# Two halves in the tail of a latent attention kernel: other orders on VectorE, ScalarE and TensorE

**Profiler page.** The page is one execution under the profiler, slowest core; times in us unless marked ns, Lnnn a source line. Parts: engine busy times, 40 slices in busy tenths (PEclk is TensorE's granted clock), DMA queues, the critical chain, the costliest instruction groups (busy, mean ns, idle before and its releaser), DMA issues.

```text
span 605.5 us, 7866 instructions
## 1 busy us (share of the span) xinstructions
PE 578.2 (95%) x2942; PEld 475.4 (79%) x2942; DVE 447.1 (74%) x496; ACT 391.0 (65%) x526; POOL 1.7 (0%) x7
## 2 busy tenths in 40 slices
PE   7999999999999999999999999999999997787896
PEld 4788888888888888888888888888888766555675
DVE  5787878778788888988888787878878748653442
ACT  6676776767677777777777776667767615661321
POOL 1000000000000000000000000000000000000000
PEclk9999999999999999999999999999999999997999
DMA  7668876776777787777876768576776700000100
GB/s 275 209 217 288 261 254 229 228 221 222 229 248 235 243 260 243 247 232 249 277 237 217 217 208 252 191 242 203 218 219 199 252 26 1 2 1 1 70 0 35
DMA packets 32949, 115.87 MB, mean 191 GB/s; under 512 B 4048, under 2 KB 4496, under 8 KB 32528
## 3 DMA queue, kind: packets, MB, share of 16 engines
q1 hardware_dynamic: 32336, 114.79, 59.3%
q10 hardware_dynamic: 576, 0.59, 0.3%
HBM read 114.84 MB, written 0.52 MB: 191 GB/s over the span
## 4 chain that ended last, share of the span: by engine, by line
PE 87%; DVE 6%; ACT 3%; DMA 2%; issue 1%; DVEq 0%; SPq 0%
PE ps L323 42%; PE ps L275 21%; PE ps L292 11%; PE ps L732 4%; PE ps L763 2%; PE ps L644 1%; PE ps L426 1%; DMA rawn<-in_ctxn 1%; DMA rawt<-in_ctxt 1%; PE ps L569 1%; ACT w L591 1%; DMA x_s<-in_x 1%; PE ps L618 1%; PE ps L479 1%; ACT zh L306 1%
## 5 line engine op out<-in xcount | busy, mean ns | idle before, releaser
L323 PE MATMUL ps<-nh,zl 128*128 128x512 f32 x392 | 145.4, 390 | 0.9 <-DVE zl L307 0.8
L323 PE MATMUL ps<-nh,zh 128*128 128x512 f32 x392 | 145.6, 391 | 0.0
L323 PE MATMUL ps<-nl,zh 128*128 128x512 f32 x392 | 145.0, 389 | 0.0
L307 DVE TENSOR_TENSOR zl<-zf,zh 128x1024 fp32r<-128x1024 f32 x49 | 60.1, 1226 | 86.0 <-ACT zh L306 86.0
L216 DVE TENSOR_TENSOR nl<-rawn,nh 128x1024 fp32r<-128x1024 f32 x98 | 116.2, 1219 | 2.9 <-ACT nh L213 2.4
L204 DVE TENSOR_TENSOR tl<-rawt,th 128x1024 fp32r<-128x1024 f32 x98 | 115.5, 1216 | 1.8 <-ACT th L199 1.6
L213 ACT ACTIVATE nh<-rawn 128x1024 fp32r<-128x1024 f32 x98 | 100.3, 1052 | 9.3 <-DMA rawn<-in_ctxn 8.9
L199 ACT ACTIVATE th<-rawt 128x1024 fp32r<-128x1024 f32 x98 | 98.6, 1053 | 4.6 <-DMA rawt<-in_ctxt 4.6
L302 ACT ACTIVATE zf<-ps 128x512 f32<-128x512 f32 x98 | 58.3, 597 | 64.3 <-PE ps L292 58.5
L323 PEld LDWEIGHTS ps<-nh,zl 128*128 128x128 f32 x392 | 73.4, 188 | 17.7 <-DVE zl L307 2.4
L323 PEld LDWEIGHTS ps<-nh,zh 128*128 128x128 f32 x392 | 73.5, 188 | 15.8 <-ACT zh L306 0.3
(11 more groups left out here) (151 smaller groups left out, 574.4 us busy)
## 6 DMA issues: line engine op xcount, KB each, us to landing
rawt<-in_ctxt SPq DMA_DIRECT2D x98, 512.0 KB, 4.7
rawn<-in_ctxn SPq DMA_DIRECT2D x98, 512.0 KB, 6.1
wst<-in_wg SPq DMA_DIRECT2D x4, 512.0 KB, 7.1
wst<-in_wu SPq DMA_DIRECT2D x4, 512.0 KB, 6.6
wds<-in_wd SPq DMA_DIRECT2D x4, 512.0 KB, 4.4
wv_s<-in_wvt SPq DMA_DIRECT2D x1, 1024.0 KB, 9.0
wq_s<-in_wq SPq DMA_DIRECT2D x1, 1024.0 KB, 7.2
wo_s<-in_wo SPq DMA_DIRECT2D x1, 1024.0 KB, 4.7
```

The lines of the kernel that those rows point to most:

```text
L307: ZL[b] = put("vector", lambda e: e.tensor_tensor(zl[b % 2][:], zf[:], zh[b % 2][:], ALU.subtract), [ZH[b]] + av, "zl")
L323: AV[b] = put("tensor", lambda e, z=z, n=n, i=i, j=j, r=r: e.matmul(bank(4 + r), z[:, j * T + r * P:j * T + r * P + P], n[:, j * D:(j + 1) ...
```

**Old kernel.**

| | before |
|---|---|
| median of 3 runs | 607.28 us |
| the profiled execution, its time | 607.27 us |
| its span in the trace | 605.5 us |
| PE busy | 578.2 us (95%) |
| DVE busy | 447.1 us (74%) |
| ACT busy | 391.0 us (65%) |
| PE busy in 540 to 550 us | 6.46 of 10 us, granted clock 0.83 |
| PE busy in 550 to 560 us | 7.87 of 10 us, granted clock 0.81 |

**Reference program.**

```python
def xattn(q, ctx):
    qp, kp, vp = q @ Wq.T + bq, ctx @ Wk.T + bk, ctx @ Wv.T + bv
    return sigmoid(qp @ kp.T / sqrt(128)) @ vp

def attn(x):
    c_kv = x @ W_kv_down                              # 256 x 128
    k_rope = rotary(c_kv @ W_k_rope)                  # 256 x 32, one for all heads
    k, v = heads(c_kv @ W_k_up), heads(c_kv @ W_v_up) # 16 heads of 32
    q, q_rope = heads(x @ W_q), rotary(x @ W_q_rope)
    s = (q @ k.T + q_rope @ k_rope.T) / 8             # per head, causal
    return softmax(s) @ v @ W_o

def ffn(x):
    onehot = one_hot(argmax(x @ gate_w.T), 8)
    g, u = x @ wg[e], x @ wu[e]                       # 8 experts of 128
    return sum over e of ((relu(g) ** 2 * u) * onehot[e]) @ wd[e]

x = x + xattn(layernorm(x), ctx)
x = x + attn(layernorm(x))
x = x + ffn(layernorm(x))
```

**Change tried.** The end of the stream gets another order of passes for the last block (`values`, for one half alone). The rotary step is split into its arithmetic (`turned`) and the two copies that spread it (`spread`), the query projection into four calls, the softmax sums into the reciprocals (`a_sums`), the spreading product (`a_spread`) and its copy (`a_spread_out`), the expert step into `square` and `inter`, the gate and up products into two calls. `experts_up` waits for the high and low parts of the norm (`HP[r][0]`) and not for the full copy, `a_scores(0)` waits for the first half's rotations alone. Some copies of PSUM change between VectorE and ScalarE. The banks of scores, transposes and experts are others. Every product and copy remains; only the query copies are of other sizes for the second group, four of 32x256 on each of the two engines in place of two of 32x512 on each.

```diff
@@ -313,17 +313,21 @@
         def values(b, js=range(4), rs=(0, 1), sig="av"):
             n_h, n_l = nh[b % 2], nl[b % 2]
             passes = [(zh[b % 2], n_h), (zl[b % 2], n_h), (zh[b % 2], n_l)]
-            for j in js:
-                turns = [(r, i) for i in ((0, 2, 1) if b else (0, 1, 2)) for r in rs] if j == 0 else \
-                    [(r, i) for r in rs for i in range(3)]
-                for r, i in turns:
-                    z, n = passes[i]
-                    nH, nL = Nh[b, j // 2], Nl[b, j // 2]
-                    wait = {0: [ZH[b], nH], 1: [ZL[b]], 2: [nL]}[i]
-                    AV[b] = put("tensor", lambda e, z=z, n=n, i=i, j=j, r=r: e.matmul(
-                        bank(4 + r), z[:, j * T + r * P:j * T + r * P + P], n[:, j * D:(j + 1) * D],
-                        start=(b == 0 and i == 0 and j == 0), stop=(b == NB - 1 and i == 2 and j == 3)),
-                        wait, sig if (j, r, i) == (3, rs[-1], 2) else None)
+            if len(rs) == 1 and js[0] == 0:
+                turns = [(j, rs[0], i) for i in (0, 2, 1) for j in js[:2]] + [(j, rs[0], i) for j in js[2:] for i in range(3)]
+            else:
+                turns = []
...
@@ -497,15 +501,18 @@
 
         ROT, KA, QA, VE = {}, {}, {}, {}
 
-        def rotate(which, r, bk, dst, mark):
+        def turned(which, r, bk, mark):
             n, k = half(r), 3 * which
             put("vector", lambda e: e.tensor_tensor(rt[:, k, n], bank(bk)[0:32, 0:P], cs_s[0:32, n], ALU.mult), [mark], "rt")
             m = put("vector", lambda e: e.tensor_tensor(rt[:, k + 1, n], bank(bk)[32:64, 0:P], cs_s[32:64, n], ALU.mult),
                     [], "rt")
-            m = put("vector", lambda e: e.tensor_tensor(rt[:, k + 2, n], rt[:, k, n], rt[:, k + 1, n], ALU.add), [m], "rt")
+            return put("vector", lambda e: e.tensor_tensor(rt[:, k + 2, n], rt[:, k, n], rt[:, k + 1, n], ALU.add), [m], "rt")
+
+        def spread(which, r, dst, mark):
+            n, k = half(r), 3 * which
             for u in range(2):
                 ROT[which, r] = put("vector", lambda e, u=u: e.tensor_copy(
-                    dst[64 * u + 32:64 * u + 64, :, n], rt[:, k + 2:k + 3, n].to_broadcast([32, 8, P])), [m], "ro")
+                    dst[64 * u + 32:64 * u + 64, :, n], rt[:, k + 2:k + 3, n].to_broadcast([32, 8, P])), [mark], "ro")
 
         def k_copies(r, bk):
             src = bank(bk).rearrange("p (t n) -> p t n", t=4)
@@ -513,46 +520,44 @@
                 KA[r] = put("scalar", lambda e, i=i: e.activation(
                     ka[64 * (i % 2):64 * (i % 2) + 32, i // 2::2, half(r)], src[32 * i:32 * i + 32], ACT.Copy), [KT[r]], "ka")
 
-        def q_copies(g, bk, mark):
-            src = bank(bk).rearrange("p (t n) -> p t n", t=2)
+        def q_copies(g, mark, src, slots):
             done = []
             for i in range(4):
-                d = qa[64 * (i % 2):64 * (i % 2) + 32, 4 * g + i // 2:4 * g + 4:2, :]
+                d, b = qa[64 * (i % 2):64 * (i % 2) + 32, slots(i), :], src[32 * i:32 * i + 32]
                 if i % 2:
-                    done.append(put("vector", lambda e, i=i, d=d: e.tensor_copy(d, src[32 * i:32 * i + 32]), [mark], "qav"))
+                    done.append(put("vector", lambda e, b=b, d=d: e.tensor_copy(d, b), [mark], "qav"))
                 else:
-                    done.append(put("scalar", lambda e, i=i, d=d: e.activation(d, src[32 * i:32 * i + 32], ACT.Copy),
-                                    [mark], "qaa"))
+                    done.append(put("scalar", lambda e, b=b, d=d: e.activation(d, b, ACT.Copy), [mark], "qaa"))
             QA[g] = done
 
-        def queries(g, bk, wait):
-            for t in range(2):
-                m = project(bank(bk)[:, T * t:T * t + T], lambda c, t=t: wq_s[:, c, P * (2 * g + t):P * (2 * g + t) + P],
-                            slice(0, T), wait, "q" if t else None)
-            return m
+        def query(t, o, wait):
+            return project(o, lambda c: wq_s[:, c, P * t:P * t + P], slice(0, T), wait, "q")
...
 
         latents(0, 1, 2, 4, 6, [])
         X1[1], RS[1] = norm_stats(1, 3, [XM[1]])
-        table(ACT.Exp)
+        k_copies(0, 4)
+        VE[0] = put("scalar", lambda e: e.activation(v_s[:, 0, :], bank(6), ACT.Copy), [VT[0]], "ve_a")
         HN.append(norm_rows(1, RS[1]))
         m = transposes(h_s, 1, 0, [HN[1], HT[0]], "lnt")
-        HT.append(put("scalar", lambda e: e.activation(hT[:, :, half(1)], chunks(0), ACT.Copy, scale=2.0), [m], "lne_a"))
+        f = turned(0, 0, 2, QR[0])
+        HT.append(put("vector", lambda e: e.tensor_scalar(hT[:, :, half(1)], chunks(0), 2.0, None, ALU.mult), [m], "lne_v"))
+        spread(0, 0, qa, f)
         latents(1, 5, 7, 3, 0, [YB])
-        rotate(0, 0, 2, qa, QR[0])
-        rotate(1, 0, 1, ka, KR[0])
-        k_copies(0, 4)
-        VE[0] = put("vector", lambda e: e.tensor_copy(v_s[:, 0, :], bank(6)), [VT[0]], "ve")
-        QT = queries(0, 1, [ROT[1, 0], HT[1], DWQ2])
-        rotate(0, 1, 7, qa, QR[1])
-        rotate(1, 1, 5, ka, KR[1])
+        table(ACT.Exp)
+        spread(1, 0, ka, turned(1, 0, 1, KR[0]))
         k_copies(1, 3)
-        q_copies(0, 1, QT)
-        VE[1] = put("scalar", lambda e: e.activation(v_s[:, 1, :], bank(0), ACT.Copy), [VT[1]], "ve_a")
+        query(0, bank(1)[:, 0:T], [ROT[1, 0], HT[1], DWQ2])
+        QT = query(1, bank(1)[:, T:2 * T], [])
+        spread(0, 1, qa, turned(0, 1, 7, QR[1]))
+        spread(1, 1, ka, turned(1, 1, 5, KR[1]))
+        q_copies(0, QT, bank(1).rearrange("p (t n) -> p t n", t=2), lambda i: slice(i // 2, 4, 2))
+        QT = query(2, bank(2)[:, 0:T], [ROT[0, 0]])
+        VE[1] = put("vector", lambda e: e.tensor_copy(v_s[:, 1, :], bank(0)), [VT[1]], "ve")
 
 
         units = [(0, list(range(8))), (0, list(range(8, 16)))] + [(1, list(range(4 * k, 4 * k + 4))) for k in range(4)]
         NU = len(units)
-        SB, TB = ((5, 7), (4, 3)), (0, 6)
+        SB, TB = ((4, 6), (5, 7)), (0, 3)
         SS, NM, EX, TR, WT, PV, AE, RR = ({} for _ in range(8))
 
         def sbank(p, u):
@@ -561,8 +566,8 @@
         def a_scores(p):
             qt, heads = units[p]
             n = P * (qt + 1)
-            wait = [*QA[heads[-1] // 8], *ROT.values(), KA[0], KA[1]] if p != 0 else \
-                [*QA[0], *ROT.values(), KA[0], CKV[1]]
+            wait = [*QA[heads[-1] // 8], *ROT.values(), KA[0], KA[1], VE[0]] if p else \
+                [*QA[0], ROT[0, 0], ROT[1, 0], KA[0], VE[0]]
             for i, h in enumerate(heads):
...
@@ -621,17 +626,22 @@
                         [WT[p, 0], WT[p, 1], VE[0], VE[1], *QA[1]] + ([RR[0]] if qt else []),
                         "pv" if (kt, i) == (qt, len(heads) - 1) else None)
 
-        def a_sums(qt, bk, wait):
+        def a_sums(qt):
             m = put("vector", lambda e: e.reciprocal(einv[:, qt, :], esum[:, qt, :]),
                     [EX[p, u] for p in range(NU) if units[p][0] == qt for u in range(2)], "rc")
-            m = put("vector", lambda e: e.tensor_copy(
+            return put("vector", lambda e: e.tensor_copy(
                 eexp[:], einv[:, qt, :].rearrange("p (h o) -> p h o", o=1).to_broadcast([P, 16, 32])),
                 [m] + ([RR[0]] if qt else []), "rc")
+
+        def a_spread(qt, bk, wait):
             for t in range(4):
                 f = put("tensor", lambda e, t=t: e.matmul(
                     bank(bk)[:, P * t:P * t + P], eexp[:, 4 * t:4 * t + 4, :].rearrange("p h o -> p (h o)"), id_s[:],
-                    start=(t == 0), stop=(t == 3)), [m, *wait], "rr" if t == 3 else None)
-            RR[qt] = put("scalar", lambda e: e.activation(rr[:], bank(bk), ACT.Copy), [f] + ([AE[0]] if qt else []), "rr_s")
+                    start=(t == 0), stop=(t == 3)), wait, "rr" if t == 3 else None)
+            return f
+
+        def a_spread_out(qt, bk, mark):
+            RR[qt] = put("scalar", lambda e: e.activation(rr[:], bank(bk), ACT.Copy), [mark] + ([AE[0]] if qt else []), "rr_s")
 
...
@@ -662,8 +672,9 @@
 
         before(0)
         exps(0)
-        QT = queries(1, 2, [])
-        q_copies(1, 2, QT)
+        q_copies(1, QT, bank(2)[:, 0:T], lambda i: 4 + i // 2)
+        QT = query(3, bank(7)[:, 0:T], [ROT[0, 1]])
+        q_copies(1, QT, bank(7)[:, 0:T], lambda i: 6 + i // 2)
         before(1)
         after(0)
         exps(1)
@@ -672,9 +683,11 @@
         exps(2)
         a_pv(0)
         before(3)
+        m = a_sums(0)
         after(2)
-        a_sums(0, 2, QA[1])
+        m = a_spread(0, 2, [m, *QA[1]])
         exps(3)
+        a_spread_out(0, 2, m)
         a_pv(1)
         a_norm(0)
         before(4)
@@ -685,22 +698,24 @@
         after(4)
         exps(5)
         a_pv(3)
+        table(ACT.Sqrt)
         XO = [project_o(0, 1, [])]
         X2 = [None, None]
-        table(ACT.Sqrt)
+        n = a_spread(1, 4, [a_sums(1), EX[4, 0]])
+        after(5)
+        a_spread_out(1, 4, n)
+        a_pv(4)
         X2[0], RS[0] = norm_stats(0, 1, [XO[0]])
```

(114 more changed lines are left out.)

**Outcome.** The kernel now needs 1.7% less time.

The kernel after takes 597.48 us (median of 4 runs, 595.92 to 598.59) against 607.36 us before (4 runs): ratio 0.9834, 95% interval 0.9807 to 0.9862, so it is faster by 9.9 us. The profiled execution after took 598.59 us, its span 596.8 us against 605.5 us: 8.7 us less.

A forecast was written before the change was run, and what follows sets the result against it. One dependency chain in the tail, with PE idle or at reduced clock during handovers, was taken to set the end. Terms 0.4 + 2.0 + 3.4 + 1.0 + 2.1 + 2.8 = 11.7 us, less 1.7, gave 597.3 us, range 594.0 to 601.5.

The forecast's parts named there:

- The main cause: In the tail, TensorE work of the other half fills gaps where PE waits for VectorE or ScalarE; little comes before 530 us.
- The end of the stream, 0.4 us: At the stream's end, before the first scores, the change may save 0.4 us.
- Second scores hardly moved: Later queries are projected earlier, but ScalarE's four half-size copies take about as long as the earlier 1.19 us.
- the clause on a slower outcome: Longer PE idle before the second scores brings the reduced clock forward, VectorE's expert queue stalls products: 609 us; slower has 0.03.
- Spreading product 0.6 us earlier: With reciprocals ahead of the third unit's transpose copy, the spreading product starts about 0.6 us earlier.
- The second output projection 2 us earlier: The second output projection, at 549.92 before, starts about 2 us earlier, as reciprocals and spreading run beside the first projection.
- Experts 3.4 us closer to the projection: Second projection covers the norm's evacuations, router moves behind first experts; these start some 3.4 us closer to the projection's end.
- 1 us from the clock: First 48 expert products took 13.62 us, 11.2 at the later rate; denser work returns 1 of these 2.4 us.
- Second half's norm and router, 2.1 us: About 2.1 us of waiting at the second half's norm and router goes under expert products.
- The two copies of the intermediates, 2.8 us: Two exposed evacuations of the transposed intermediates, about 1.4 us each, go under products: 2.8 us in the sum.
- 1.7 us off for VectorE: Deduction of 1.7 us from the summed gain, because VectorE's in-order list may hold up a half.

**Why the prediction was right.**

The forecast was 597.3 us (594.0 to 601.5), from 11.7 us of terms less 1.7; measured 597.48 us. The total is right, and some terms are off in ways that cancel.

**The main cause holds.** The gain comes from covering TensorE's waits for norm copies, router and intermediate copies with products of the other half. From the first output projection to the end the profiled kernel went from 67.2 to 57.4 us. With only this part of the change the stretch takes 57.5 us and the kernel 599.83 us, 1.1% less; with only the part ahead of it, 606.23 us against 606.48, no gain. With the first half's norm uncovered again the kernel took 603.11 us, with the second half's norm and the last copies uncovered again 602.81 us: each gives back about half of the 9.9 us. At a mean granted clock of 0.994 these two took 599.62 and 601.24 us, and 601.06 us, against 598.09 with the whole change: 1.5 to 3.1 us and 3.0 us, about the waits of 2.1 and 3.5 us that are open again in their traces. The rest of the 5 us goes with a lower mean clock. The part ahead is not worth nothing either: at 0.991 its runs were some 0.8 us shorter than those of the kernel before, but six of its ten runs had a mean clock of 0.988, against three of the thirteen of the kernel before beside it.

**The end of the stream, 0.4 us.** Right. From VectorE's last low part in the stream (TensorE waits for it) to the first value projection it is 5.79 us against 6.26 (485.97 behind 480.18, 486.21 behind 479.95), 0.47 us less. It holds in every trace: 5.77 to 5.80 us in the six kernels with the new order there, 6.25 us in the other one with the old. On the clock of the trace only 0.24 us are seen, since the stream itself ran 0.23 us later.

**Second scores hardly moved.** So it was: 519.56 us against 519.47. ScalarE's four copies of 32x256 took 1.56 us behind the same exponentials, a little more than the 1.19 us of the two copies before, but those scores also waited for VectorE's copies up to 519.2 us. What the sum left out, and only the clause on a slower outcome named, is the low clock: earlier queries leave TensorE idle for 3.5 us there, and 16 score products took 2.08 us instead of 1.16. With zeros multiplied in that stretch they took 1.16 us again, and the way to the first output projection fell from 19.8 to 18.0 us. That points to the idle stretch as what let the clock fall: all five traces with this order and no zeros have a fall between 518.1 and 520.5 us, the one with zeros has none. It is one trace with zeros, and two of the four runs without them also had a mean clock of 0.997. Nor is the old order safe from it: with only the second part of the change a spell came at 533 us, behind the wait for the reciprocals.

**Spreading product 0.6 us earlier.** Right, though the sum of the forecast did not count it: the product of the first half starts 3.78 us behind the scores of the fourth unit against 4.35 before, and from the scores of the fourth unit to those of the fifth 5.51 us against 6.01 before, 0.5 us.

**The second output projection 2 us earlier.** The forecast had reciprocals and spreading run beside the first projection. This step failed in size: the way from the first projection to the second is 1.13 us shorter, and on the clock of the trace the second starts 0.10 us earlier. ScalarE and VectorE of the kernel after, timeline (start, us, engine, line, operation, shapes, count, [idle before <-releaser]):

```profile
540.94 0.25 DVE L630 RECIPROCAL einv<-esum 128x16 f32<-128x16 f32 x1 [0.81 <-ACT w L596]
...
544.80 0.69 DVE L613 COPY wT<-ps 128x512 f32<-128x512 f32 x1 [3.14 <-PE ps L603]
545.41 0.68 DVE L438 TENSOR_TENSOR x_s<-ps,x_s 128x512 f32<-128x512 f32 x1
...
548.14 0.55 DVE L451 TENSOR_SCALAR h_s<-x_s,st 128x512 f32<-128x512 f32 x1
548.60 0.68 DVE L647 TENSOR_TENSOR aT<-ps,rr 128x512 f32<-128x512 f32 x1
...
548.75 1.07 PE L411 MATMUL ps<-id_s,h_s 128*128 128x128 f32 x4 [2.46 <-DVE h_s L451]
```

The reciprocals do run beside the first projection (540.94), as forecast. But the norm's row work, which begins with the addition at 545.41 us, now stands in VectorE's list behind the transpose copy of 544.80, and that one waited for TensorE: the addition starts 6.04 us behind the first projection where before it was 3.66. The row work lasts up to 548.69 us and holds back the last factor of the projection (548.60). The transposes of the norm also stand ahead of the projection on TensorE now, and they take 1.07 us at the low clock (0.45 at full).

**Experts 3.4 us closer to the projection, and 1 us from the clock.** The forecast had the norm's copies covered by the second projection and the router moved behind the first experts. Both happened. The gap of 4.41 us between the projection's end and the experts is gone whole, 1.0 us more than forecast, but the projection itself took 4.70 us, at the low clock in part, instead of 3.70. That the stage comes out 3.4 us shorter is luck in the number. The router costs 0.79 us behind the first 24 products. As for the clock, the first 48 products take 11.19 us instead of 13.62, 2.4 us. Before, TensorE waited for the norm's copies, and the low clock lasted to 563 us; after, the second projection runs at it in part and the experts at full clock. Against these 2.4 us, where 1 was forecast, stand losses that the sum did not have: 1.0 us in the projection, 0.6 us in the transposes ahead of it and 0.9 us in the second scores. In the two traces the clock gives about nothing on balance (10.2 us at the low level in each), so the term of 1 us is not borne out as a gain of the whole.

**Second half's norm and router, 2.1 us.** Right: norm transposes, waits and router took 3.56 us before and 0.49 + 0.81 us after: 2.3 us.

**The two copies of the intermediates, 2.8 us, and 1.7 us off for VectorE.** Behind the second half's router the kernel before took 27.1 us and the kernel after 25.8, 1.3 us less; the forecast's two terms leave 1.1. Why, TensorE's and VectorE's timelines of the kernel after show (columns as above):

```profile
572.69 0.65 PE L765 MATMUL ps<-id_s,it 128*128 128x128 f32 x4 [1.61 <-DVE it L760]
```

```profile
568.83 1.22 DVE L788 TENSOR_TENSOR wdl<-wds,wdh 128x1024 fp32r<-128x1024 f32 x1
569.97 0.68 DVE L770 TENSOR_TENSOR itl<-ps,ith 128x512 fp32r<-128x512 f32 x1
570.57 0.68 DVE L754 SCALAR_TENSOR_TENSOR gm<-ps,oh 128x512 f32<-128x512 f32 x1
571.94 0.69 DVE L760 TENSOR_TENSOR it<-ps,g 128x512 f32<-128x512 f32 x1 [0.69 <-ACT g L757]
```

TensorE's second transposes of the intermediates waited 1.61 us for L760, which stands in VectorE's list behind the split of a weight (1.22 us), a low part and the masked product, and waits 0.69 us for ScalarE's square. The Trainium skill ("TensorE: Matmul & The Clock Gate", Part 1, "Architectural detail: the array is 16× 32×32, not 1× 128×128") says that ACT and DVE "are strict FIFO"; in this trace VectorE keeps its order, and the 1.61 us are the price as read from the timeline, close to the 1.7 us taken off. No run moved the weight's split out of the way.

**The clock from run to run.** The forecast had the clock as one term of 1 us; from run to run it is what the time goes by. In the later runs beside the experiments the kernel before took, by the mean granted clock of a run, 604.7 to 605.7 us at 0.994, 606.2 to 607.9 at 0.991 and 0.992, 607.9 to 610.4 at 0.988 and 0.989. The four runs after were 595.92 and 596.86 us at 0.997, 598.09 at 0.994, 598.59 at 0.991. At an equal mean clock the change is worth 7 to 8 us (598.09 against 605.0, the median of the six at 0.994; 598.59 against 606.7, the median of the nine at 0.991 and 0.992); two of its runs stand at 0.997, which none of before reached. How much of the remaining 2 to 3 us the clock gives on average stays open with four runs.

**What to carry to other kernels.**

In a chain of small steps with two independent halves, let each wait of TensorE for an evacuation be filled with a product of the other half, and look at what the order does on VectorE, whose list gave back 1.6 us here. An open wait can cost more than its length: 2.1 and 3.5 us of wait put back cost about 5 us each in the medians, with the clock at its low level behind it in the traces, and about their own length between runs of equal mean clock. Before an operand is made earlier, see what else its user waits for: the earlier queries here only left TensorE idle while ScalarE copied.

**What was not expected of the hardware.**

The fall of the clock wanders. In five kernels with the same order up to the second scores the idle stretch ahead of them is as long (3.5 us, ending between 518.8 and 519.9 us), yet the 16 score products took 2.08 us in two of them, 1.57 and 1.28 us in two others, and 1.16 us in one, where by the shares the clock fell at 520.4 us, after them. The Trainium skill ("TensorE: Matmul & The Clock Gate", Part 1, "What's actually happening") calls the number of products at the low clock at a kernel's start "run-variable". Here it varies in the middle of a kernel too, and one kernel's runs went from 595.92 to 598.59 us. Where products of zeros stood in an idle stretch, the clock did not fall: with 14 of them the granted clock was 1.00 from 513 to 527 us, and with 10 of them ahead of the first half's norm transposes it was 1.00 from 543 to 555 us, where the traces of the change alone and of three other kernels with that order fall between 547.5 and 549.7 us. That is one trace for each place.
